# Writing out a software loop over batches in a five-engine attention and feed-forward kernel

### What does this kernel compute?

```python
# x, ctx: (128, 256, 512) float32; 8 heads of 64
def layer(x, ctx):
    q = layernorm(x); k = v = ctx
    gi = concat([q, k, v])                       # gates
    ig, fg = gi @ igate_w.T + igate_b, gi @ fgate_w.T + fgate_b
    cs = cumsum(log_sigmoid(fg))                 # over the 256 positions
    log_D = where(tril, cs[:, None] - cs[None, :], -inf) + ig[None, :]
    D = exp(log_D - max(log_D))
    C = (q @ k.T) / sqrt(64) * D                 # per head
    h = (C / (max(|sum(C)|, exp(-max(log_D))) + eps)) @ v
    x = x + layernorm_per_head(h) * out_w
    z = fp8(layernorm(x).bf16 / input_scale)     # feed-forward: one fp8 product
    return x + bf16((z @ fp8(kernel / kernel_scale)) * scales) + bias
```

### Which lines change?

The loop on the engines is gone. `slots` calls `slot` for each of the 140 values from -8 to 131, with the batch as an integer. So each count in a wait and each address of a DMA is a constant, `Batch` has no round, and the constraints on the number of batches fall away. The slots are the same, in the same order on every engine, and so are the tiles, the semaphores and the `If` of PE and DVE.

```diff
--- before.py
+++ after.py
@@ -10,8 +10,6 @@
 X_RING = 4
 C_RING = 4
 
-ROUND = 16
-
 FIRST, LAST = -8, 4
 
 
...
@@ -21,31 +19,23 @@
 class Batch:
 
 
-    def __init__(self, it, k):
-        self.it, self.k = it, k
+    def __init__(self, k):
+        self.k = k
 
     def __add__(self, d):
-        return Batch(self.it, self.k + d)
+        return Batch(self.k + d)
 
     def __sub__(self, d):
-        return Batch(self.it, self.k - d)
-
-    @property
-    def known(self):
-        return isinstance(self.it, int)
-
-    @property
-    def index(self):
-        return self.it * ROUND + self.k
+        return Batch(self.k - d)
 
     def exists(self, batches):
-        return not self.known or 0 <= self.index < batches
+        return 0 <= self.k < batches
 
     def follows(self, batches):
-        return not self.known or self.index >= batches
+        return self.k >= batches
 
     def count(self, each, done, unit=1):
-        return self.it * (each * ROUND // unit) + each * (self.k // unit) + done
+        return each * (self.k // unit) + done
 
 
 class Step:
...
@@ -245,20 +235,15 @@
 
         block = es.enter_context(nc.Block())
 
-        def slots(eng, slot, *mode):
-            for k in range(FIRST, ROUND):
-                slot(Batch(0, k), *mode)
-            with eng.Fori(1, B // ROUND - 1) as it:
-                for k in range(ROUND):
-                    slot(Batch(it, k), *mode)
-            for k in range(ROUND + LAST):
-                slot(Batch(B // ROUND - 1, k), *mode)
+        def slots(slot, *mode):
+            for index in range(FIRST, B + LAST):
+                slot(Batch(index), *mode)
 
         def slots_by_range(eng, slot):
             with eng.If(eng.value_load(wide[0:1, 0:1].bitcast(i32)) > 0):
-                slots(eng, slot, True)
+                slots(slot, True)
             with eng.Else():
-                slots(eng, slot, False)
+                slots(slot, False)
 
         def live(b):
             return b.exists(B)
...
@@ -297,7 +282,7 @@
         @block.sync
         def _(sp):
             def rows_of(t, b):
-                return t[bass.ds(b.index, 1), :, :].rearrange("o (t p) e -> p (o t) e", p=P)
+                return t[bass.ds(b.k, 1), :, :].rearrange("o (t p) e -> p (o t) e", p=P)
 
             def load_x(b):
                 r = b.k % X_RING
```

More of the change, by code:

```diff
@@ L79, in build_kernel @@
     WIDE_PIECES = C * S // P
-    assert (T, C, U, DH) == (2, 4, 2, 64) and B % ROUND == 0 and ROUND % RING == 0 and B >= 3 * ROUND
+    assert (T, C, U, DH) == (2, 4, 2, 64)
     es = ExitStack()
@@ L313, in context @@
             def context(b):
-                return ctx[bass.ds(b.index, 1), :, :, :].rearrange("o p t (c e) -> p (o t) c e", c=C)
+                return ctx[bass.ds(b.k, 1), :, :, :].rearrange("o p t (c e) -> p (o t) c e", c=C)
             def load_c(b):
@@ L327, in load_keys @@
                     sp.wait_ge(*scored[1].of(b - RING))
-                sp.dma_start(kT[:, r, :, :], keys[bass.ds(b.index, 1), :, :, :].rearrange("o p c s -> p (o c) s")).then_inc(keys_in[r], 16)
+                sp.dma_start(kT[:, r, :, :], keys[bass.ds(b.k, 1), :, :, :].rearrange("o p c s -> p (o c) s")).then_inc(keys_in[r], 16)
             def load_first(b):
@@ L371, in slot @@
                     load_first(m + 1)
-            slots(sp, slot)
+            slots(slot)
             sp.wait_ge(stored, 16 * B)
@@ L783, in slot @@
                     keep_heads(m + 3)
-            slots(act, slot)
+            slots(slot)
         @block.vector
@@ L1058, in slot @@
             def slot(m, wide_z):
-                if m.known and m.index in range(FIRST, FIRST + C):
-                    ffn_weights(m.index - FIRST)
+                if m.k in range(FIRST, FIRST + C):
+                    ffn_weights(m.k - FIRST)
                 if live(m + 8):
@@ L1172, in slot @@
                     residual(m + 6, 0)
-            slots(pool, slot)
+            slots(slot)
 def shape_constants(n_heads):
```

### What did one profiled run look like?

The page is one execution under the profiler, slowest core; times in us unless marked ns, Lnnn a source line. Parts: engine busy times, 40 slices in busy tenths (PEclk is TensorE's granted clock), DMA queues, the critical chain, the costliest instruction groups (busy, mean ns, idle before and its releaser), DMA issues.

```text
span 1932.4 us, 90535 instructions
## 1 busy us (share of the span) xinstructions
PE 1644.7 (85%) x36110; PEld 1246.7 (65%) x36236; DVE 1751.7 (91%) x4704; ACT 1261.3 (65%) x2881; POOL 828.0 (43%) x656
## 2 busy tenths in 40 slices
PE   1689899888889888889898889888888988889985
PEld 1467677666666666667666667666666666666662
DVE  5589999999989999899998999889998999999995
ACT  1457776766667766677675667667666667667653
POOL 0044544444454444454443444444444444445453
PEclk9999999999999999999998999989999999999997
DMA  4256776666667766677765767656666767667542
GB/s 154 91 174 207 219 225 199 212 203 191 203 206 209 219 195 195 189 224 223 202 202 175 216 198 227 198 181 205 209 196 208 214 196 213 200 195 227 164 147 86
DMA packets 329957, 376.57 MB, mean 195 GB/s; under 512 B 17168, under 2 KB 214672, under 8 KB 329504
## 3 DMA queue, kind: packets, MB, share of 16 engines
q1 hardware_dynamic: 329504, 370.40, 63.5%
HBM read 303.22 MB, written 67.11 MB: 192 GB/s over the span
## 4 chain that ended last, share of the span: by engine, by line
PE 58%; DVE 24%; issue 15%; ACT 2%; DVEq 1%; SPq 0%; DMA 0%; ACTq 0%
PE work L514 11%; PE y L552 8%; PE qk L482 7%; PE turn L412 5%; PE turn L401 5%; PE arg L451 4%; DVE bn L862 3%; PE work L526 3%; PE y L537 3%; DVE bn_h L924 2%; DVE dec L886 2%; PE arg L457 2%; DVE bn L955 2%; PE work L494 2%; PE arg L461 2%
## 5 line engine op out<-in xcount | busy, mean ns | idle before, releaser
L1155 POOL TENSOR_TENSOR x<-x,w_out 128x512 f32<-128x512 f32 x256 | 375.1, 1466 | 987.0 <-DVE x L949 987.0
L1160 POOL TENSOR_TENSOR x<-x,o_sb 128x512 f32<-128x512 f32 x256 | 328.3, 1303 | 16.4 <-DMA o_sb<-in_x 15.3
L514 PE MATMUL work<-c_sb,dec 128*64 128x65 f32 x4096 | 310.1, 233 | 14.4 <-issue 14.4
L607 ACT ACTIVATE qT<-turn 128x512 f32<-128x512 f32 x256 | 152.9, 597 | 253.1 <-PE turn L401 253.1
L514 PE MATMUL work<-c_first,dec 128*64 128x65 f32 x4096 | 308.6, 232 | 6.8 <-DVE carry L893 4.7
L514 PEld LDWEIGHTS work<-c_first,dec 128*64 128x64 f32 x4096 | 294.4, 148 | 17.1 <-issue 11.1
L514 PEld LDWEIGHTS work<-c_sb,dec 128*64 128x64 f32 x4096 | 294.5, 148 | 15.6 <-issue 15.6
L552 PE MATMUL y<-w_ffn,zq 128*128 128x512 bf16 x1024 | 266.3, 383 | 26.6 <-issue 17.8
L621 ACT ACTIVATE dec<-arg 128x384 f32<-128x384 f32 x512 | 246.0, 480 | 44.6 <-PE arg L463 44.0
L482 PE MATMUL qk<-qT,kT 64*64 64x64 f32 (+1 forms) x8192 | 236.6, 248 | 15.9 <-issue 15.5
L886 DVE TENSOR_TENSOR dec<-qk,dec 128x768 f32<-128x768 f32 x256 | 242.3, 946 | 6.6 <-PE qk L482 6.6
(11 more groups left out here) (122 smaller groups left out, 4656.0 us busy)
## 6 DMA issues: line engine op xcount, KB each, us to landing
x_sb<-in_x SPq DMA_DIRECT2D x128, 512.0 KB, 6.2
kT<-in_keys SPq DMA_DIRECT2D x128, 512.0 KB, 4.4
c_sb<-in_ctx SPq DMA_DIRECT2D x256, 256.0 KB, 4.5
o_sb<-in_x SPq DMA_DIRECT2D x128, 512.0 KB, 4.4
out<-o_sb SPq DMA_DIRECT2D x128, 512.0 KB, 3.1
c_first<-in_ctx SPq DMA_DIRECT2D x256, 128.0 KB, 4.4
w_ffn<-in_L_ffn_kernel SPq DMA_DIRECT2D x1, 512.0 KB
w_out<-in_L_xattn_out_w SPq DMA_DIRECT2D x1, 256.0 KB
```

The costliest lines, as they stand in the source:

```text
L514: last = mm(work_ps[rows, u, c * W:(c + 1) * W], heads_dec[:, slot * Q:(slot + 1) * Q], src, start=True, stop=True)
L1155: pl.tensor_tensor(h, h, w_out[:, :], ALU.mult).then_inc(h_scaled[t].sem, 1)
L1160: pl.tensor_tensor(x1[:, b.k % 2, t, :], x1[:, b.k % 2, t, :], o_sb[:, b.k % 2, t, :], ALU.add).then_inc(x1_set[t].sem, 1)
```

### How fast was the old version?

| what | us |
|---|---|
| median of 3 runs | 1940.22 |
| lowest and highest run | 1937.8, 1942.3 |
| the profiled execution's own time | 1934.12 |
| its span, first to last instruction | 1932.4 |

### What did the forecast say?

No engine alone was taken as the bound: DVE and PE wait for each other within a slot. Branches 28.7 plus register arithmetic 4.8, clock and fetches nothing, made 33.5 us off 1940.2: 1907 us, range 1891 to 1922.

### Faster or slower?

Change in run time: -1.2%.

| what | before | after |
|---|---|---|
| median, us | 1939.01 (4 runs, 1931.7 to 1942.3) | 1911.33 (4 runs, 1906.9 to 1918.4) |
| span of the profiled execution, us | 1932.4 | 1907.4 |

The ratio of after to before is 0.9877, with a 95% interval of 0.984 to 0.9914: 1.2% less, about 24 us of 1939 (17 to 31 by the interval). The plain difference of the two medians is 27.7 us and that of the two spans 25.0. The forecast was 33.5 us less and 1907. So the change is faster as forecast and 1911 lies inside the stated range, but the gain is smaller than the sum said; 33.5 us (1.73%) lies outside the interval.

What follows compares the result with a forecast made beforehand.

Steps and rivals of the forecast that it cites:

- The bound: DVE busy 91%, PE 85%, waiting for each other within a slot; neither bounds alone, so slot lengths price an interruption.
- Term 1: Loop's back edge: five taken branches removed, 5.74 us each by lengths of four-slot groups, 28.7 us in all.
- Term 2: Register arithmetic of 96 looped slots on PE, DVE and ACT removed: 0.2 us a group, 4.8 us for 24.
- SP's queue and the landings: SP's register work and branch cost nothing, since SP loads several batches ahead and no loop wait is for a landing.
- Term 3: PE's clock: group length follows it, but the written-out yardstick already contains its slow stretches, so nothing is added.
- The sign that I named: 16-slot windows all 222 to 229 us, no group over 60, group clocks 0.94 to 0.97, hardly any 1.00 or 0.89.
- Term 4: Code fetching: 38 packets in a loop round against 36 written out, so writing out adds no fetch.
- (A): All six loop rounds take the first written-out window's 222.2 us: gain 47.1 us, to 1893; chance 0.17.
- (B): Only PE's stops at the taken branches come back: gain 19.1 us, to 1921; chance 0.18.
- (C): No change, 1940: extra time at a round's end recurs every 16 slots and isn't the branch's; chance 0.02.
- (D): Slower: PE's slow stretches fall with each scan in longer form, groups at 58.7 us, to 1969; chance 0.03.

Runs made afterwards that it cites:

- place 213: Changed kernel, six PE semaphore increments fewer per four-slot group, so every group starts near instruction 213 of a 256-instruction PE code block; ratio 0.9794 to the kernel before.
- `pe_out`: Kernel before with only PE's slots written out; DVE, ACT, SP and POOL keep the loop of 16; ratio 0.9935.
- places 89 and 213: Two written-out kernels, six PE increments fewer a group than the changed kernel, groups fixed at PE code-block position 89 or 213; ratios 0.9789 and 0.9794.

### Why was the prediction right, and where its sum was off?

**The bound.** It said that the price of a stop must be read from the length of groups. That held. DVE's busy time per 16 slots stayed at 215 to 217 us.

**Term 1, 28.7 us for five taken branches.** The mechanism is right: the stops went with the branches, the kernel with one branch gains as much as the one without any, and PE alone written out gains half. The size holds for the groups themselves, 62.1 before and 1356.9 / 24 = 56.5 after, 27.6 for five. On the second chip it is 61.9 and 57.0, 24 for five. The term doesn't hold for any number of branches: with 11 the run was shorter than with five. The groups behind a branch are short, 55.0 us at clock 1.00, and the branches may have shortened the groups I took as a yardstick; but the groups ahead of any branch are as short, so this isn't shown.

**Term 2, 4.8 us for the register arithmetic.** This is the term that failed. It rested on six written-out groups, 56.12 in the mean. The 24 of the changed kernel average 56.5, and 57.0 in the second trace. The other 19 groups became not 3.8 us shorter (19 x 0.2) but 4.2 longer: 19 x 56.54 = 1074.2 against 1070.0. The 27.6 of the five less these 4.2 are the 23.4 us that the stretch lost. The arithmetic itself costs nothing that a run here can show: the body of 48 has it in 96 slots, at 0.9837. Six groups were too few when single groups of one kernel range from 54.5 to 59.9. And a written-out window of the kernel before isn't the pace of the same code in the changed one: batches 0 to 15 went from 222.2 to 225.6 us, and from 221.6 to 229.3 on the second chip. Why straight code runs slower in the changed kernel is open.

**The wait that is late next.** I costed SP's queue and the landings at nothing, because no wait of DVE or PE was put down to a landing. After the change DVE waits 13.3 us for POOL, and POOL 40.9 for `o_sb`. The same rows have 2.0 and 24.1 us in the kernel before on the second chip, 14.1 and 48.9 with the body of 48, and 24.1 and 77.3 at place 213. DVE's wait is 13 us or more in every trace in which PE is written out or loops once, and under 4 where PE loops over 8 or 16 slots. But it doesn't follow the time of a run: the changed kernel's second trace has 19.6, the faster one with 64 increments 14.0, and `pe_out`, which gains half as much, 15.1:

```profile
DVE bn L960 <- POOL x L1165: 15.1, 14, 1.9
```

It is of the size of what is missing (33.5 less 24), but no run took it away (a third buffer for `o_sb` wasn't tried), so how much of the missing part it accounts for is open.

**Term 3, the clock.** That it adds nothing was right; the mean clock is 0.952 against 0.954 (0.953 against 0.946 on the second chip), although five slow stretches of PE had been put down to the branches. The sign that I named was half wrong: the groups at 1.00 did vanish, but that groups stay between 222 and 229 us per 16 slots didn't hold (234.1 and 218.4). That no group is over 60 us held in the first trace (59.9) and not in the second (61.9).

**Term 4, the fetches.** Right: 290 packets on q8, 301 in the kernel before, 294 with one taken branch, and with 11 of them

```profile
q8 instruction: 312, 5.11, 1.1%
```

Writing out saves nothing but the two or so that each taken branch fetches again.

**The rivals.** (A) fell: only the last full window was below 222.2. (B) gave 1921 and the median came 10 us below it, but its gain of 19.1 us lies inside the interval of 17 to 31 and the forecast's 33.5 doesn't: by the ratio's 24 us the run is nearer to (B). That the groups at clock 1.00 behind a branch are lost came true; that this is what cost the rest isn't shown. That the median came within 5 us of 1907 is in part luck. (C) and (D) fell, (C) by the interval and by the stops that are gone. (D)'s price never came, though three groups over its 58.7 did.

### What carries over to other kernels?

A taken back edge cost an engine a stop of 1.5 to 6 us here where its body had 344 instructions or more, and under 0.3 us where it had 185 or fewer; count each engine's own. Look for idle time put down to "issue" ahead of the first instruction of the body, and for its price in the length of the stretch around it, not in the sum of the engines' stops, which overlap. Write out the engine that matters, or make the body much longer: three times the slots in the body got as much here as no loop at all. And take a yardstick from as many repetitions as the term will be multiplied by, and look whether code that the change leaves alone keeps its time: here it didn't.

### What did the runs show that I had not expected?

More taken branches made a shorter run: 11 of them with a body of 8 slots at a ratio of 0.9927, five with a body of 16 at 1, with the stops on DVE longer (45.3 us in 11, 4.1 each) than in the earlier trace rows (2.3 each) or in the second trace of the kernel before (2.9).

Written-out code that the change doesn't touch took 3.4 and 7.7 us longer per 16 batches in the changed kernel.

A small change of PE's stream that computes nothing moved this kernel by more than half the change itself: 64 increments at the start, 0.9809 against 0.9883. With 128 it is 0.9904, not clear of the changed kernel's interval, and with 128 in the looped kernel 1.0084, most of it at the start. The cause isn't settled: the place in a fetched block has at most a small part in it, by the stretches of 1337.7 and 1354.2 us at places 89 and 213.

A granted clock of 0.982 instead of 0.952 bought nothing.
